# An image tower of one layer on 8 cores: two more chunks of the first pair multiplied in fp32, and new orders on every engine

**Profile.** How to read it: one execution, slowest core, us unless ns; L and a number is a source line. 1 busy time by engine, 2 the same in 40 slices (tenths; PEclk the granted TensorE clock), 3 DMA queues, 4 the chain that set the end, 5 groups by cost and what they waited for, 6 DMA issues and landing times.

```text
span 112.8 us, 2145 instructions; the slowest of 8 cores (111.0 to 112.8 us)
## 1 busy us (share of the span) xinstructions
PE 106.0 (94%) x662; PEld 102.0 (90%) x662; DVE 90.3 (80%) x273; ACT 66.3 (59%) x162; POOL 38.5 (34%) x48
## 2 busy tenths in 40 slices
PE   6946999999999999999999999999999999999970
PEld 6815889999999999999999999999999999999970
DVE  0058887779874976969797899999999999999972
ACT  5213062340831592671769738989999998967410
POOL 6300000553065730343002030047689396343000
PEclk9999599999999999999999999999999999999999
DMA  3989988992007030002000200000000000303034
GB/s 94 253 249 297 292 293 194 296 302 102 3 1 147 1 60 0 0 3 47 8 6 3 38 17 0 0 6 0 0 0 0 0 0 12 142 0 142 0 142 142
DMA packets 5578, 9.29 MB, mean 82 GB/s; under 512 B 568, under 2 KB 3904, under 8 KB 5568
## 3 DMA queue, kind: packets, MB, share of 16 engines
q1 hardware_dynamic: 5568, 9.17, 28.5%
HBM read 7.55 MB, written 1.61 MB: 81 GB/s over the span
## 4 chain that ended last, share of the span: by engine, by line
PE 86%; DMA 6%; DVE 3%; SPq 1%; issue 1%; DVEq 0%
PE bank L835 20%; PE bank L836 19%; PE bank L837 19%; PE bank L974 8%; PE bank L954 7%; DMA first<-in_first 6%; PE bank L859 6%; PE bank L995 2%; PE bank L963 2%; PE bank L891 2%; SPq L549 1%; PE bank L877 1%; DVE gate L781 1%; PE bank L956 1%; DVE gate L774 1%
## 5 line engine op out<-in xcount | busy, mean ns | idle before, releaser
L283 POOL TENSOR_TENSOR hL<-hT,hH 128x392 fp32r<-128x392 f32 x5 | 5.7, 1136 | 21.4 <-ACT hH L277 15.5
L974 PE MATMUL bank<-PT,ht 98*128 98x196 f32 (+1 forms) x64 | 9.9, 299 | 0.0
L397 ACT ACTIVATE hT<-bank,first 128x392 f32<-128x392 f32 x5 | 2.9, 588 | 11.8 <-PE bank L837 7.8
L974 PEld LDWEIGHTS bank<-PT,ht 98*128 98x128 f32 x64 | 9.7, 190 | 0.0
L954 PE MATMUL bank<-hT,q 128*98 128x98 f32 (+1 forms) x64 | 9.2, 289 | 0.0
L571 POOL TENSOR_TENSOR rstd_shift<-var_epsY,minus_half 98x4 f32<-98x4 f32 x4 | 4.1, 1030 | 14.6 <-DVE var_epsY L700 14.6
L566 POOL TENSOR_TENSOR rstd<-var_epsX,minus_half 98x4 f32<-98x4 f32 x4 | 4.1, 1013 | 14.7 <-DVE var_epsX L700 14.7
L606 ACT ACTIVATE P<-P,neg_max 98x98 f32<-98x98 f32 (+1 forms) x16 | 6.5, 411 | 4.0 <-DVE neg_max L741 4.0
L835 PE MATMUL bank<-pat1H,WpH 128*128 128x392 f32 x16 | 6.0, 373 | 2.4 <-DVE pat1L L283 2.0
L673 DVE BATCH_NORM_STATS2 statX<-bank 98x6 f32<-98x256 f32 x16 | 6.5, 422 | 2.0 <-PE bank L859 2.0
L283 POOL TENSOR_TENSOR xkL<-xk,xkH 128x392 fp32r<-128x392 f32 x6 | 6.2, 1036 | 4.5 <-DVE xkH L277 2.7
(11 more groups left out here) (174 smaller groups left out, 376.2 us busy)
## 6 DMA issues: line engine op xcount, KB each, us to landing
first<-in_first SPq DMA_DIRECT2D x6, 328.0 KB, 6.5
pix<-in_x SPq DMA_DIRECT2D x5, 392.0 KB, 7.9
out<-gate SPq DMA_DIRECT2D x7, 196.0 KB, 1.9
...
```

What stands on the lines that cost most here:

```text
L283: return eng.tensor_tensor(o, full, f32(high), ALU.subtract)
L974: mm = pe.matmul(bank("Z", a, m)[:, i * T + k * TT:(i + 1) * T], ht[a % HT_RING][:, 2 * i + k, e], PT[a % 2][:, i, key_block(k)], start=k ...
```

**Timings so far.**

- time, median of 3 runs: 115.33 us (114.65 to 128.59)
- time of the profiled execution: 115.01 us
- its span on the slowest core (core 6); all cores: 112.8 us; 111.0 to 112.8 us
- span of core 2: 112.5 us
- TensorE matmuls busy (PE): 106.0 us, 94% of the span
- VectorE, ScalarE, GpSimd busy: 90.3, 66.3, 38.5 us
- core 6's mean granted clock; core 2's: 0.985; 1.000
- core 6's granted clock between 9 and 18 us: 0.81
- PE busy in core 2 between 18 and 100 us: 81.72 of 82 us
- core 6's waits of PE: low half of chunk 2; first warm-up tile; low half of weights: 2.0; 1.1; 0.3 us
- DMA share of core 6 from 0 to 9, 9 to 18, 30 to 40 us: 0.76, 0.91, 0.21

**Task.**

```python
patches = x.reshape(n, c, h, P, w, P).transpose(0, 2, 4, 3, 5, 1).reshape(n, h * w, P * P * c)   # 64 x 196 x 768
h = einsum('npd,ed->npe', patches, W) + b + positional_embedding(256)
s = layernorm(h)
scores = where(causal, einsum('bsd,de,bte->bst', s, qk, s) / 16, -inf)
h = h + einsum('bst,btd,de->bse', softmax(scores), s, ov)
y = layernorm(h)
y_prev = y shifted by one token, zeros in front
xr, xk = mu_r * y + (1 - mu_r) * y_prev, mu_k * y + (1 - mu_k) * y_prev
h = h + sigmoid(xr @ W_r.T) * (square(relu(xk @ W_k.T)) @ W_v.T)
```

**Change tried.**

`FIRST_SPLIT` names the first pair's chunks that are done in halves. It shrinks to chunk 4, so that chunks 2 and 3 are multiplied natively as 0, 1 and 5 already are. The tiles into which chunks 2 and 3 were split stay free, which alters two conditions on reuse. With it the PSUM banks, the choice of engine per step (a is ScalarE, v VectorE, g GpSimd), the order on each engine and the order of the DMA issues are replaced. No operation other than that of chunks 2 and 3 is added or removed.

```diff
-FIRST_SPLIT = (2, 3, 4)
+FIRST_SPLIT = (4,)
 ...
 ENGINES = {
-    "x2_normal": "aavvaaaavvaaaavv", "first_high": "--vva-vv-", "first_low": "--vvv-vv-", "wp_high": "aaaava",
-    "wp_low": "gvvvvv", "pat_high": "-vvavaava", "pat_low": "-vvvgvggv", "last_gated": "vv", "embed_T": "aavavava",
+    "x2_normal": "aavvaaaavvaaaaaa", "first_high": "----a-vv-", "first_low": "----v-vv-", "wp_high": "vvavvv",
+    "wp_low": "gggvvv", "pat_high": "-vaaaavva", "pat_low": "-vvvvvvgv", "last_gated": "vv", "embed_T": "vavaavav",
 ...
         def first_high_part(eng, n):
             eng.wait_ge(first_came[n], 16)
-            if n >= PC:
-                for m in range(DC):
-                    eng.wait_ge(*embedded[m].done(0, 0))
 ...
         def patches_high(eng, a, g):
             eng.wait_ge(*pix_came(a, g))
-            if a >= 1:
+            if a >= 2 or any(n // 2 == g for n in FIRST_SPLIT):
 ...
-            chunk_of_second(6); chunk_of_second(7); patches(1, 1); patches(1, 2); weight(0); patches(2, 0); patches(2, 1)
-            patches(2, 2); weight(3); patches(3, 1); weight(1); weight(2); patches(3, 0); patches(3, 2); line_of_x(0); row_of_x(0)
+            chunk_of_second(6); chunk_of_second(7); patches(1, 1); patches(1, 2); patches(2, 0); weight(0); weight(1)
+            patches(2, 1); patches(2, 2); patches(3, 0); weight(3); patches(3, 1); patches(3, 2); line_of_x(0); weight(2)
 ...
-            embed_first(0, 1); embed_first(0, 0); embed_first(1, 0); embed_first(1, 1); embed_first(2, 0); embed_first(2, 1)
-            embed_first(3, 0); embed_first(3, 1); embed_first(4, 0); embed_first(5, 0); embed_first(4, 1); embed_first(5, 1)
+            embed_first(0, 0); embed_first(0, 1); embed_first(1, 0); embed_first(1, 1); embed_first(2, 0); embed_first(3, 0)
+            embed_first(2, 1); embed_first(3, 1); embed_first(4, 1); embed_first(4, 0); embed_first(5, 0); embed_first(5, 1)
             embed_chunk(6, 0); embed_chunk(6, 1); turn_h(0, 0); turn_h(0, 1); embed_chunk(7, 1); embed_chunk(7, 0); embed(1, 1, 1)
```

The head of VectorE's list:

```diff
-            wp_low_part(dve, 1); columns_ready(); first_high_part(dve, 2); wp_low_part(dve, 2); first_low_part(dve, 2)
-            first_high_part(dve, 3); first_low_part(dve, 3); wp_low_part(dve, 3); wp_high_part(dve, 4); wp_low_part(dve, 4)
-            first_low_part(dve, 4); first_high_part(dve, 6); first_low_part(dve, 6); first_high_part(dve, 7)
-            first_low_part(dve, 7); patches_high(dve, 1, 1); patches_low(dve, 1, 1); wp_low_part(dve, 5); patches_high(dve, 1, 2)
+            wp_high_part(dve, 0); columns_ready(); wp_high_part(dve, 1); wp_high_part(dve, 3); wp_low_part(dve, 3)
+            wp_high_part(dve, 4); wp_low_part(dve, 4); first_low_part(dve, 4); first_high_part(dve, 6); first_low_part(dve, 6)
+            embedding(dve, 0, 0); first_high_part(dve, 7); first_low_part(dve, 7); patches_high(dve, 1, 1); patches_low(dve, 1, 1)
 ...
```

More of the change, by code:

```diff
@@ L75 @@
 ENGINES = {
-    "x2_normal": "aavvaaaavvaaaavv", "first_high": "--vva-vv-", "first_low": "--vvv-vv-", "wp_high": "aaaava",
-    "wp_low": "gvvvvv", "pat_high": "-vvavaava", "pat_low": "-vvvgvggv", "last_gated": "vv", "embed_T": "aavavava",
[L78 to L82, removed]
+    "x2_normal": "aavvaaaavvaaaaaa", "first_high": "----a-vv-", "first_low": "----v-vv-", "wp_high": "vvavvv",
+    "wp_low": "gggvvv", "pat_high": "-vaaaavva", "pat_low": "-vvvvvvgv", "last_gated": "vv", "embed_T": "vavaavav",
+    "ht_done": "aaaavvaa", "q_done": "avavvavv", "p_normal": "aavaaavavavaavaa", "pt_done": "vvaaaavvaavvaaaa",
+    "z_high": "vaaaaaaa", "prev_r": "aaaaaaaa", "prev_k": "aaaaaaaa", "relu_done": "aaaaaaaa", "kk_done":
+    "aaaavaaa", "result_done": "vvvvvvv", "ov_high": "a", "ov_low": "v", "added": "vv", "x_line_copied": "vaaa",
+    "w_high": "a-vva", "w_low": "v-vvg", "h_high": "avvvvava", "h_low": "vgvgggvg", "r_high": "vvavvava", "r_low":
+    "ggggvvgv", "k_high": "aaaaavaa", "k_low": "ggggvggv", "kk_high": "vaaaaava", "kk_low": "ggvvgvvv",
 }
@@ L549, in _ @@
                 sp.dma_start(first[:, n, :], head[n]).then_inc(first_came[n], 16)
-            chunk_of_second(6); chunk_of_second(7); patches(1, 1); patches(1, 2); weight(0); patches(2, 0); patches(2, 1)
-            patches(2, 2); weight(3); patches(3, 1); weight(1); weight(2); patches(3, 0); patches(3, 2); line_of_x(0); row_of_x(0)
-            weight(4); line_of_x(1); row_of_x(1); line_of_x(2); row_of_x(2); line_of_x(3); row_of_x(3); store(0, 0); store(0, 1)
-            store(1, 0); store(1, 1); store(2, 1); store(2, 0); store(3, 0); store_last(0); store_last(1)
+            chunk_of_second(6); chunk_of_second(7); patches(1, 1); patches(1, 2); patches(2, 0); weight(0); weight(1)
+            patches(2, 1); patches(2, 2); patches(3, 0); weight(3); patches(3, 1); patches(3, 2); line_of_x(0); weight(2)
+            weight(4); row_of_x(0); line_of_x(1); row_of_x(1); line_of_x(2); row_of_x(2); line_of_x(3); row_of_x(3); store(0, 0)
+            store(0, 1); store(1, 0); store(1, 1); store(2, 1); store(2, 0); store(3, 0); store_last(0); store_last(1)
             for k in range(2):
@@ L591, in _ @@
             pool.wait_ge(power_made, 1)
[L592 to L598, removed]
+            wp_low_part(pool, 0); wp_low_part(pool, 1); wp_low_part(pool, 2); rstd_of_x(0); hidden_low(pool, 0, 1)
+            patches_low(pool, 3, 1); hidden_low(pool, 1, 1); rstd_of_x(1); weight_low_part(pool, 4); hidden_low(pool, 2, 0)
+            rstd_of_x(2); hidden_low(pool, 2, 1); hidden_low(pool, 3, 1); rstd_of_x(3); rstd_of_y(0); rstd_of_y(1)
+            k_low_part(pool, 0, 0); k_low_part(pool, 0, 1); r_low_part(pool, 0, 0); r_low_part(pool, 0, 1); rstd_of_y(2)
+            kk_low_part(pool, 0, 0); k_low_part(pool, 1, 0); k_low_part(pool, 1, 1); kk_low_part(pool, 0, 1)
+            r_low_part(pool, 1, 0); rstd_of_y(3); r_low_part(pool, 1, 1); k_low_part(pool, 2, 1); k_low_part(pool, 3, 0)
+            kk_low_part(pool, 2, 0); r_low_part(pool, 3, 0)
         @block.scalar
@@ L617, in _ @@
             act.activation(first_exp[:], first_exp[:], ACT.Exp)
[L618 to L645, removed]
+            wp_high_part(act, 2); first_high_part(act, 4); embedding(act, 0, 1); patches_high(act, 1, 2); hidden_high(act, 0, 0)
@@ new lines, in _ @@
+            ht_part(act, 0, 0); patches_high(act, 2, 0); patches_high(act, 2, 1); ht_part(act, 0, 1); patches_high(act, 2, 2)
+            embedding(act, 1, 1); weight_high_part(act, 0); embedding(act, 2, 0); patches_high(act, 3, 2); q_part(act, 0, 0)
+            ht_part(act, 1, 0); line_of_x_copy(act, 1); exponential(0, 0); halve(act); exponential(0, 1); ht_part(act, 1, 1)
+            weight_high_part(act, 4); normal(act, 0, 0); normal(act, 0, 1); exponential(0, 2); exponential(0, 3)
+            hidden_high(act, 2, 1); normal(act, 0, 3); q_part(act, 1, 0); embedding(act, 3, 0); pt_part(act, 0, 2)
@@ new lines, in _ @@
+            pt_part(act, 0, 3); line_of_x_copy(act, 2); ov_high_part(act); exponential(1, 0); q_part(act, 2, 1); exponential(1, 1)
+            hidden_high(act, 3, 1); normal(act, 1, 0); z_high_part(act, 0, 1); exponential(1, 2); normal(act, 1, 1)
+            ht_part(act, 3, 0); exponential(1, 3); exponential(2, 0); normal(act, 1, 3); exponential(2, 1); line_of_x_copy(act, 3)
+            pt_part(act, 1, 0); pt_part(act, 1, 1); normal(act, 2, 1); exponential(2, 2); exponential(2, 3); pt_part(act, 2, 0)
@@ new lines, in _ @@
+            ht_part(act, 3, 1); normal(act, 2, 3); z_high_part(act, 1, 0); pt_part(act, 2, 1); z_high_part(act, 1, 1)
+            exponential(3, 0); exponential(3, 1); exponential(3, 2); normal(act, 3, 0); exponential(3, 3); normal(act, 3, 2)
+            x2_tokens(act, 0, 0); x2_tokens(act, 0, 1); normal(act, 3, 3); z_high_part(act, 2, 0); z_high_part(act, 2, 1)
+            previous_r(act, 0, 0); pt_part(act, 3, 0); pt_part(act, 3, 1); pt_part(act, 3, 2); previous_k(act, 0, 0)
+            previous_k(act, 0, 1); previous_r(act, 0, 1); pt_part(act, 3, 3); k_high_part(act, 0, 0); k_high_part(act, 0, 1)
@@ new lines, in _ @@
+            x2_tokens(act, 1, 0); x2_tokens(act, 1, 1); z_high_part(act, 3, 0); x2_tokens(act, 1, 2); z_high_part(act, 3, 1)
+            x2_tokens(act, 1, 3); relu(act, 0, 0); previous_k(act, 1, 0); previous_r(act, 1, 0); relu(act, 0, 1)
+            previous_r(act, 1, 1); square(act, 0, 0); square(act, 0, 1); previous_k(act, 1, 1); k_high_part(act, 1, 0)
+            x2_tokens(act, 2, 2); k_high_part(act, 1, 1); x2_tokens(act, 2, 3); kk_high_part(act, 0, 1); tanh(0, 0)
+            r_high_part(act, 1, 0); previous_r(act, 2, 0); previous_r(act, 2, 1); previous_k(act, 2, 0); previous_k(act, 2, 1)
@@ new lines, in _ @@
+            relu(act, 1, 0); tanh(0, 1); relu(act, 1, 1); square(act, 1, 0); k_high_part(act, 2, 0); square(act, 1, 1)
+            x2_tokens(act, 3, 0); x2_tokens(act, 3, 1); kk_high_part(act, 1, 0); kk_high_part(act, 1, 1); x2_tokens(act, 3, 2)
```

(111 more changed lines are left out.)

10 lines of the change are left out of this document (removed), and 30 rows, old and new, of the table BANKS.

**Forecast.** TensorE's own instruction stream was taken as the bound; 0.3 us from the head and 0.3 us from the slowest core's clock made 0.6 us, giving 114.7 us, with 113.5 to 116.2 us as the 8-in-10 range.

**Outcome.** Run time went up by 1.2%.

The changed kernel took 116.5 us (median of 4 runs, 116.25 to 116.55) against 115.0 us for the kernel before, a ratio of 1.0123 with a 95% interval from 1.0072 to 1.0173: 1.2% slower. Some executions of a kernel run in a slower state, as the one of 128.59 us of the kernel before did, and the ratios in this document leave them out.

What follows compares the result with a forecast made beforehand.

Steps and rivals of the forecast that it cites:

- TensorE's full body: TensorE busy for 81.72 of the 82 us from 18 to 100 us on core 2, leaving later orders almost nothing to win.
- follows unchanged: Behind the head: chunks 4 and 5 and everything up to the end were to follow unchanged.
- the way to the other side: Middle: new orders put a statistic, row or halved tile behind other work; TensorE waits some 1.5 us, time 116.5 us.
- the low half of chunk 4: Head: this half, queued behind two VectorE subtractions of 0.57 and 0.43 us, keeps the gain to 0.3 us.
- earlier readiness of chunk 4's low half: Head: with less in VectorE's queue, ready some 0.3 us earlier, at about 11.7 instead of 12.05 us.
- 0.48 us of extra work: Head, TensorE: four products turn native, at 0.66 us instead of 0.54 us each, 4 x 0.12 us more.
- the waits saved: Head: TensorE's waits on halved data, 0.84 us before chunk 2 (goes wholly) and 0.31 us before chunk 4.
- 0.3 us back from its low clock: Core 6, clock 0.81 between 9 and 18 us after 2.0 us idle: a shorter idle stretch may spare 0.3 us.

**Why the prediction was wrong: the body did not follow unchanged.**

- **Main cause.** The changed kernel is slower because TensorE stands three times in the body, the stretch from the first product of chunk 6 to the start of the last product, where the kernel before kept it busy: on core 0 the three gaps are 0.35, 1.01 and 0.68 us, together 2.04 us of the 2.33 us by which the body grew (93.61 to 95.94 us), and the kernel before shows no wait there. Small edits to the lists of VectorE and GpSimd at three places, with every bank, engine and product left as changed, brought the body back to 93.78 us and the spans of cores at full clock from 113.8 to 111.9 us, against 112.0 us for the kernel before.
- **The step that failed.** The prediction took TensorE's full body (81.72 of 82 us busy) to mean that the later orders had nothing to win, and then wrote that everything behind chunk 5 "follows unchanged". A full engine says only the first: new orders have much to lose there. The diff replaced every list, and this was priced only as the way to the other side: a wait of 1.5 us in the middle and 116.5 us. Waits of this kind are what happened, but that its time was met exactly is partly luck: the waits were 2.0 us and the body grew by 2.3 us, and the time grew by only 1.5 because in the profiled executions the head was shorter and the slowest core stood nearer to the median. The range ended at 116.2 us and left it out, and the predicted value of 114.7 us took none of it in.
- **The gap of 1.01 us.** GpSimd's power for the second pair's rstd took 2.01 us instead of 1.01, because VectorE's subtraction of two SBUF tensors (0.96 us) ran beside it. With that subtraction moved two short steps later in VectorE's list the power took 1.01 us on all eight cores, although the variance before it had not moved. The lists' slack decides whether this costs anything: in the kernel before the power ended at 34.84 us (33.83 + 1.01) and TensorE came to it at 35.57 us, 0.7 us later; in the changed kernel it would have ended at 37.92 us (36.91 + 1.01), and TensorE was there at 37.96. So the new order had used up the slack, and the overlap made a gap of it.
- **The gap of 0.68 us** has the same cause with the roles turned. VectorE's negation of 98x2 numbers took 1.25 us beside GpSimd's subtraction of a 128x512 weight, which the changed table of engines had taken from VectorE, and ScalarE's exponentials and query copy queued behind the negation. Without the collision the negation took 0.17 us and the gap was gone, both with GpSimd's subtraction moved 17 us later and with VectorE's subtraction moved.
- **Length and order of the two collisions.** The Trainium skill, in "SBUF — State Buffer", section "SBUF: two separate sides", states that a VectorE operation with two SBUF inputs, or in a mode that takes two ports, and a GpSimd operation that reads SBUF share one pair of ports as an exclusive lock: whichever starts first has it for the whole instruction, and the other is blocked. In length the traces agree: 1.01 + 0.96 = 1.97 us for the power, 2.01 measured, and the negation ended at 43.22 us, 0.02 us after GpSimd's subtraction. In who goes first they do not: the power is recorded from 36.91 us, 0.18 us before VectorE's subtraction, and it was the power that grew. No run shows in which mode the negation ran.
- **The gap of 0.35 us** is one of order: VectorE waited 0.95 us for the copy of a line of rstd before it centred the query-key weight, whose halves TensorE's first query product needs. With the two steps exchanged the gap was gone.
- **Where it was right, as far as is shown.** The head was to be 0.3 us shorter, limited by the low half of chunk 4. In the two profiled executions it was 0.39 us shorter (14.23 to 13.84 us), and TensorE waited for that half on seven of eight cores. But three kernels that differ from the changed one only in steps behind the head took 14.22, 14.12 and 14.03 us for it in executions of their own, so how much the head gained is not shown. Neither is the earlier readiness of chunk 4's low half: its first product started at 11.68 us instead of 12.07 (medians) in the same pair, and at 12.06, 11.96 and 11.87 us in the other three. Put alone into the kernel before, the native products left the span at full clock at 112.0 us: the prediction's 0.48 us of extra work and the waits saved balance, within what these spans show. The time of that kernel was 1.0% below the kernel before (ratio 0.9904, interval 0.9856 to 0.9952), with fewer cores at a low clock; why is open.
- **A step that cannot be judged.** The prediction gave the slowest core 0.3 us back from its low clock. In the kernel before that was core 6, with 0.81 between 9 and 18 us, and it came to chunk 6 at 15.52 us where the median core came at 14.23; the changed kernel's cores had mean clocks of 0.996 to 1.000, and its core 6 came at 13.60 us. With one profiled execution of each, nothing shows that the change did this.
- **The sum, after the fact:** head -0.39, body +2.32, tail +0.21 makes +2.14 us for the median core, where the spans show 2.15 (111.65 to 113.8 us). The slowest core was 1.15 us above the median before and 0.6 us after, so the slowest span grew by 1.6 us and the time by 1.5 us.
